# Three-part down projection on eight cores: a second level of Strassen-like halving in part one too, with longer runs of pairs, split casts and a moved load

## What was changed

Part one of down gets a run of five nested pairs (units U_DN+2 to U_DN+11), and part two's run grows from four pairs to five. Since part one has 15 slices, its halves are 8 and 7 slices long: the small products, the sums of weights (small1 to small4) and the sums of h (subform) take the uneven halves, and the spare slice is copied or negated. The formed sums of h for all three parts get new places in memory, and the loads of h for the next part come at the same turns in parts one and two. The casts of one block of down's weights to f16, which run beside the gate and up stage, are cut into halves, and two of them are issued between the weight loads of a pair. The last of three pieces of h's block 12 for part one is issued behind the accumulators' loads of unit UL, and VectorE's form5 comes later in that stretch.

```diff
--- before.py
+++ after.py
@@ -31,7 +31,7 @@
 KC = [15, 14, 14]
 KC0 = [0, 15, 29]
 NST = 1 + len(KC)
-NCAST = len(KC) * DTP
+NCAST = 2 * len(KC) * DTP
 NGU = 2 * JH
 U_DN = NGU + DTP
 NU = U_DN + len(KC) * DTP
@@ -60,11 +60,16 @@
 NNP = 7
 UW = NGU + 2 * NNP
 UA = UW - 2
-RUNS = [range(NGU, UW, 2), range(U_DN + DTP + 2, U_DN + DTP + 10, 2),
+RUNS = [range(NGU, UW, 2), range(U_DN + 2, U_DN + 12, 2), range(U_DN + DTP + 2, U_DN + DTP + 12, 2),
         range(U_DN + 2 * DTP + 2, U_DN + 2 * DTP + 14, 2)]
 PAIRS = [g for run in RUNS for g in run]
 FIRSTS = [run[0] for run in RUNS]
 LASTS = [run[-1] for run in RUNS]
+
+
+def last_of(g):
+
+    return min(x for x in LASTS if x >= g)
 
 
 def pair_before(g):
@@ -188,10 +193,8 @@
 
 HP = 3
 H_CUT = [[(0, 5), (5, 10), (10, n)] for n in KC]
-H_TURN2 = {1: ("F1", 0, 0), 2: ("F1", 0, 1), 4: ("F1", 0, 2), 8: ("F3", 2, 0), 10: ("F3", 2, 1),
-           11: ("F3", 2, 2), 12: ("F4", 3, 0), 13: ("F4", 3, 1), 14: ("F4", 3, 2)}
-H_TURN = {1 + n: (f, block, n % HP) for n, (f, block) in enumerate(
-    x for x in (("F1", 0), ("F4", 3), ("F3", 2)) for _ in range(HP))}
+H_TURN = {1: [("F1", 0, 0)], 2: [("F1", 0, 1)], 4: [("F1", 0, 2)], 10: [("F3", 2, 0)],
+          12: [("F3", 2, 1), ("F4", 3, 0)], 13: [("F3", 2, 2), ("F4", 3, 1)], 14: [("F4", 3, 2)]}
 
 HB = {(j, p): 4 * j + n + 1 for j in range(JH) for n, p in enumerate(BLOCKS)}
 
@@ -243,7 +246,11 @@
 
 def place_of(q, b):
 
-    return 4 if nested(q) and b == 0 and q // 2 % 2 == (1 if q < DTP else 0) else b
+    if not nested(q) or b > 0:
+        return b
+    if q < DTP:
+        return 4 if q // 2 % 2 else b
+    return 4 if (last_of((NGU + q) // 2 * 2) - (NGU + q) // 2 * 2) // 2 % 2 == 0 else b
 
 
 def loads(q, b):
@@ -291,7 +298,7 @@
 
 def second_place(g):
 
-    return g in PAIRS and g >= U_DN and (g - FIRSTS[chunk(g)]) // 2 % 2 == 1
+    return g in PAIRS and g >= U_DN and (last_of(g) - g) // 2 % 2 == 0
 
 
 W_COUNT = {0: 26, 1: 25}
@@ -301,9 +308,9 @@
     W_COUNT[_k] += 1
     W_11[_u] = (_k, 16 * W_COUNT[_k])
 
-SUB_PLACE = [None, {"F2": 1, "F4": 2}, {"F2": 9, "F4": 8}]
+SUB_AT = [{"F4": 119, "F2": 131}, {"F4": 30, "F2": 15}, {"F4": 119, "F2": 133}]
 SUBS = [("F4", "e1"), ("F4", "e0"), ("F4", "e2"), ("F4", "t1"), ("F2", "e1"), ("F2", "e0"), ("F2", "e2"), ("F2", "t1")]
-DS = {(c, f, p): 8 * (c - 1) + n + 1 for c in (1, 2) for n, (f, p) in enumerate(SUBS)}
+DS = {(c, f, p): 8 * c + n + 1 for c in range(3) for n, (f, p) in enumerate(SUBS)}
 
 
 def build_program():
@@ -504,13 +511,21 @@
 
     def sub(c, f, p):
 
-        n = KC[c] // 2
-        o = PLACE0[SUB_PLACE[c][f]] * KB + ("e1", "e0", "e2", "t1").index(p) * n * 256
-        return mem[:, o:o + n * 256]
-
-    def hquarter(c, f, kh, ch):
-        n = KC[c] // 2
-        return hg(c, f, kh * n, n).rearrange("p (k n) -> p k n", n=HT)[:, :, ch * 256:(ch + 1) * 256]
+        hi = KC[c] // 2
+        lo = KC[c] - hi
+        i = ("e1", "e0", "t1", "e2").index(p)
+        at = SUB_AT[c][f]
+        o = at * KB + i * lo * 256
+        if c == 0 and f == "F4" and p == "t1":
+            o = 191 * KB
+        if c == 0 and f == "F4" and p == "e2":
+            o = at * KB + 2 * lo * 256
+        return mem[:, o:o + (hi if p == "e2" else lo) * 256]
+
+    def hquarter(c, f, kh, ch, n=None):
+        lo = (KC[c] + 1) // 2
+        n = n or (KC[c] - lo if kh else lo)
+        return hg(c, f, kh * lo, n).rearrange("p (k n) -> p k n", n=HT)[:, :, ch * 256:(ch + 1) * 256]
 
     def s1_of(u):
         return s1u if 2 <= u < NGU and u % 2 else wsum[:, 0:KH * 128]
@@ -685,11 +700,12 @@
                     a_load(q + 3, 1)
                     a_stored(q - 2, 0)
                     a_stored(q - 1, 0)
-                    h_piece(0, F4, 3, s_h12, 2)
                 a_stored(q + 1, 3)
                 a_load(q + 3, 3)
                 a_stored(q + 1, 2)
                 a_load(q + 3, 2)
+                if m == 6:
+                    h_piece(0, F4, 3, s_h12, 2)
                 if 0 < m and q + 2 < 2 * NNP:
                     a_stored(q + 1, 1)
                     a_load(q + 3, 1)
@@ -706,13 +722,11 @@
                 if 1 <= c < len(KC):
                     if turn(q) == 1:
                         sy.wait_ge(s_mm, MM[U_DN + (c - 1) * DTP - 1, "P4"])
-                    h_turn = H_TURN if c == 1 else H_TURN2
-                    if turn(q) in h_turn:
-                        if c == 2 and turn(q) == 8:
-                            sy.wait_ge(s_mm, MM[LASTS[1] - 2, "A4"])
-                        if c == 2 and turn(q) == 12:
-                            sy.wait_ge(s_mm, MM[LASTS[1], "D4"])
-                        f, block, i = h_turn[turn(q)]
+                    if u == LASTS[c]:
+                        sy.wait_ge(s_mm, MM[u - 2, "A4"])
+                    if u == LASTS[c] + 2:
+                        sy.wait_ge(s_mm, MM[LASTS[c], "D4"])
+                    for f, block, i in H_TURN.get(turn(q), []):
                         h_piece(c, f, block, {0: s_h11, 3: s_h12, 2: s_h22}[block], i)
                 if c < len(KC) and turn(q) == DTP - 1:
                     if c == 0:
@@ -748,8 +762,9 @@
                             ).then_inc(w_in(u, t, h)[0], 16)
 
             def cast_piece(n):
-                c, d = divmod(n, DTP)
-                k0, k1 = KC0[c], KC0[c] + KC[c]
+                c, d = divmod(n // 2, DTP)
+                m = KC[c] // 2
+                k0, k1 = (KC0[c], KC0[c] + m) if n % 2 == 0 else (KC0[c] + m, KC0[c] + KC[c])
                 g.dma_start(dwc[d, :, k0 * 128:k1 * 128],
                             dw[d, 1][:, 1, k0:k1, :].rearrange("p k m -> p (k m)")).then_inc(s_cast, 16)
 
@@ -809,14 +824,17 @@
                 q_load(u, 0, 1)
                 g.wait_ge(s_mm, MM[u - 2, "A4"])
                 q_load(u + 1, 0, 1)
+                i = u // 2 - 2
+                pieces = range(i * NCAST // (JH - 1), (i + 1) * NCAST // (JH - 1))
+                cast_piece(pieces[0])
                 g.wait_ge(s_mm, MM[u - 2, "P7"])
                 q_load(u, 1, 0)
                 g.wait_ge(s_mm, MM[u - 1, "P7"])
                 q_load(u + 1, 1, 0)
+                cast_piece(pieces[1])
                 g.wait_ge(s_mm, MM[u - 2, "D4"])
                 q_load(u + 1, 1, 1)
-                i = u // 2 - 2
-                for n in range(i * NCAST // (JH - 1), (i + 1) * NCAST // (JH - 1)):
+                for n in pieces[2:]:
                     cast_piece(n)
 
             for u in range(NGU + 2, UW + 2, 2):
@@ -853,7 +871,7 @@
             for i in range(2):
                 g.wait_ge(s_ast[i][1], 16 * stores(2 * NNP - 2 + i, 1))
             for u in range(U_DN, NU):
-                if u - 2 - u % 2 not in PAIRS or u < FIRSTS[1]:
+                if u - 2 - u % 2 not in PAIRS:
                     g.wait_ge(s_mm, MM[u - 2, "P1"])
                     g.wait_ge(s_sum, SM[u - 2, "S2"])
                     g.wait_ge(s_sum, SM[u - 2, "S3"])
@@ -928,9 +946,10 @@
                     i.then_inc(s_mm, 1)
 
                 def small(out, w, o, x, start):
-                    for k in range(n // 2):
+                    m = n // 2 if o else n - n // 2
+                    for k in range(m):
                         i = t.matmul(out[:, 0:256], w[:, o + k * 128:o + (k + 1) * 128], x(k),
-                                     start=(start and k == 0), stop=(k == n // 2 - 1), skip_group_check=True)
+                                     start=(start and k == 0), stop=(k == m - 1), skip_group_check=True)
                     i.then_inc(s_mm, 1)
 
                 if p[0] in "AD" and u >= NGU:
@@ -942,8 +961,8 @@
                     cols = lambda a: (lambda k: a[:, k * 256:(k + 1) * 256])
                     raw = lambda kh, ch: (lambda k: qhalf_k(f, kh, ch, k))
                     if down:
-                        raw = lambda kh, ch: (lambda k: hg(c, f, kh * (n // 2) + k, 1)[:, ch * 256:(ch + 1) * 256])
-                    hi = n // 2 * 128
+                        raw = lambda kh, ch: (lambda k: hg(c, f, kh * (n - n // 2) + k, 1)[:, ch * 256:(ch + 1) * 256])
+                    hi = (n - n // 2) * 128
                     first = u == NGU
 
                     def formed(p):
@@ -1261,13 +1280,13 @@
                 v.tensor_sub(wsm(2, n), quad(u, 0, 1, n), wsm(1, n)).then_inc(s_sum, 1)
 
 
-            half = [1024]
-
-            def lo(q):
-                return q[:, 0:half[0]]
-
-            def hi(q):
-                return q[:, half[0]:2 * half[0]]
+            def lo(g, q):
+                n = (kcount(g) + 1) // 2
+                return q[:, 0:n * 128]
+
+            def hi(g, q):
+                n = (kcount(g) + 1) // 2
+                return q[:, n * 128:kcount(g) * 128]
 
             def small1(g, x):
                 wg, wu, w1 = pairw(g, x)
@@ -1301,26 +1320,29 @@
                     v.wait_ge(s_sum, SM[g + 1, "S4"])
                     v.wait_ge(s_mm, MM[g, "E5"])
                     v.wait_ge(s_sum, SM[g, "Es2"])
```

(42 more changed lines are left out.)

## The program it belongs to

```python
def reference(x, weight, bias, gate_w, gate_s, up_w, up_s, down_w, down_s):
    xn = _layernorm(x, axis=-1)                    # x: 4 x 2048 x 4096, f32
    attn = jnp.einsum('bsi,oi->bso', xn, weight) + bias          # 4096 x 4096
    gate = silu(jnp.einsum('bsd,od->bso', xn, gate_w) * gate_s)  # 11008 x 4096, int32
    up = jnp.einsum('bsd,od->bso', xn, up_w) * up_s              # 11008 x 4096
    ffn = jnp.einsum('bsd,od->bso', gate * up, down_w) * down_s  # 4096 x 11008
    return x + attn + ffn
```

## The kernel as it stood

| what | value |
|---|---|
| time, median of 3 | 3442.82 us (3442.04 to 3443.55) |
| the profiled execution | 3444.39 us |
| span of its slowest core | 3442.8 us (cores 3436.3 to 3442.8) |
| granted TensorE clock | 0.998 to 0.999 on all cores |
| TensorE busy | 3397.2 us (99%), 21,218 matmuls |
| VectorE busy | 2483.0 us (72%) |
| chain that ended last | TensorE 95%, DMA 4% |

### Its profile

One profiled execution on the slowest core, in us unless ns is written; L12 is line 12 of the kernel. 1 busy time (PEld: TensorE's weight loads), 2 busy tenths in 40 slices (PEclk: granted clock), 3 DMA queues, 4 the chain that ended last, 5 costly groups with the idle time before them and its releaser, 6 DMA issues.

```text
span 3442.8 us, 63930 instructions; the slowest of 8 cores (3436.3 to 3442.8 us)
## 1 busy us (share of the span) xinstructions
PE 3397.2 (99%) x21218; PEld 2072.8 (60%) x21218; DVE 2483.0 (72%) x3659; ACT 352.4 (10%) x628; POOL 352.7 (10%) x670
## 2 busy tenths in 40 slices
PE   6999999999999999999999999999999999999999
PEld 3566666666666666666666665554444445544554
DVE  7888888888888888888888875565544476547664
ACT  4111111111111111111111100000000000000000
POOL 1111011111111011101111010010000001101000
PEclk9999999999999999999999999999999999999999
DMA  9888887788778877777777789989788778986886
GB/s 167 141 141 141 141 141 139 140 137 147 134 140 144 146 136 136 143 143 143 126 145 138 143 177 198 194 192 212 177 212 200 163 178 195 211 211 155 191 200 146
DMA packets 203742, 556.27 MB, mean 162 GB/s; under 512 B 23200, under 2 KB 45216, under 8 KB 203424
## 3 DMA queue, kind: packets, MB, share of 16 engines
q0 software_dynamic: 92832, 336.11, 61.9%
q1 hardware_dynamic: 77184, 155.24, 13.9%
q10 hardware_dynamic: 33408, 60.83, 4.8%
HBM read 778.06 MB, written 109.05 MB: 258 GB/s over the span
## 4 chain that ended last, share of the span: by engine, by line
PE 95%; DMA 4%; issue 0%; DVE 0%; ACT 0%; POOL 0%; DVEq 0%; ACTq 0%; SPq 0%; POOLq 0%
PE ps L932 35%; PE ps L926 34%; PE ps L921 27%; DMA mem<-xq 1%; DMA mem<-xst 1%; DMA mem<-xf 1%; DMA mem<-gp 1%; DMA yac<-mem 0%; DVE mem L1794 0%; DVE mem L1869 0%; DVE mem L1631 0%; DVE mem L1232 0%; POOL mem L740 0%; DVE mem L1929 0%; DVE mem L1622 0%
## 5 line engine op out<-in xcount | busy, mean ns | idle before, releaser
L926 PE MATMUL ps<-mem 128*128 128x512 f16 x5632 | 1270.8, 380 | 10.5 <-DVE mem L1232 5.5
L932 PE MATMUL ps<-mem 128*128 128x256 f16 x11018 | 1272.1, 273 | 5.8 <-DMA mem<-xst 1.9
L932 PEld LDWEIGHTS ps<-mem 128*128 128x128 f16 x11018 | 1074.8, 98 | 222.1 <-issue 17.3
L921 PE MATMUL ps<-mem 128*128 128x512 f16 x4312 | 943.5, 379 | 0.7 <-DVE mem L1876 0.6
L926 PEld LDWEIGHTS ps<-mem 128*128 128x128 f16 x5632 | 551.7, 98 | 614.3 <-issue 18.8
L921 PEld LDWEIGHTS ps<-mem 128*128 128x128 f16 x4312 | 421.6, 98 | 494.6 <-issue 2.5
L1466 DVE TENSOR_TENSOR mem<-ps,mem 128x256 f32<-128x256 f32 x1008 | 405.6, 419 | 265.5 <-PE ps L932 219.2
L747 POOL DMA_DIRECT2D mem<-up x172 | 90.9, 528 | 1330.3 <-PE ps L932 982.2
L1413 DVE TENSOR_TENSOR mem<-mem 128x2048 f16<-128x2048 f16 x168 | 204.2, 1216 | 0.0
L1247 DVE TENSOR_TENSOR mem<-mem 128x2048 f16<-128x2048 f16 (+2 forms) x150 | 177.9, 1186 | 20.4 <-DVE mem L1232 20.3
L1232 DVE TENSOR_TENSOR mem<-mem 128x2048 f16<-128x2048 f16 (+2 forms) x150 | 177.2, 1182 | 5.9 <-DMA mem<-up 2.7
(11 more groups left out here) (65 smaller groups left out, 1120.3 us busy)
## 6 DMA issues: line engine op xcount, KB each, us to landing
mem<-gp POOLq DMA_DIRECT2D x172, 512.0 KB, 11.1
mem<-up POOLq DMA_DIRECT2D x172, 512.0 KB, 7.7
mem<-xst SPq DMA_DIRECT2D x86, 512.0 KB, 10.0
yac<-mem ACTq DMA_DIRECT2D x168, 256.0 KB, 7.3
mem<-yac SPq DMA_DIRECT2D x168, 256.0 KB, 6.7
mem<-dw POOLq DMA_DIRECT2D x96, 448.0 KB, 7.9
mem<-wt POOLq DMA_DIRECT2D x64, 512.0 KB, 10.1
mem<-dw POOLq DMA_DIRECT2D x48, 480.0 KB, 7.9
```

The costliest lines, as they stand in the source:

```text
L921: i = t.matmul(out, lhs(k), hg(c, f, k, 1), start=(start and k == 0), stop=(k == n - 1), skip_group_check=True)
L926: i = t.matmul(out3, lhs(k), xk(f, k), start=(start and k == 0), stop=(k == n - 1), skip_group_check=True)
L932: i = t.matmul(out[:, 0:256], w[:, o + k * 128:o + (k + 1) * 128], x(k), start=(start and k == 0), stop=(k == n // 2 - 1), skip_group_chec ...
```

## Expected

The prediction took TensorE to bound the kernel in down, by the number and width of its matmuls. Nested pairs (7.6 us) and a removed wait (2.0 us) summed to 9.6 us, giving 3433.2 us, range 3430.5 to 3438.0 us.

## Timing with the edit

About level: a run takes 0.31% less time than it did.

The changed kernel took 3432.07 us, the median of all 8 runs, where the kernel before, run beside it, took 3443.41 us, also the median of 8. The medians of the others are 3431.7 and 3442.8 us; the ratio is 0.9969 with a 95% interval of 0.9960 to 0.9978, so the kernel is faster by about 0.3% (10.7 us). A second session gave 3434.8 us (3434.2 to 3436.1, 6 runs) against 3445.0 us (3443.4 to 3449.2, 23 runs).

The account below looks back on a forecast made before the run.

Parts of the forecast that it names:

- The price of a nested pair: In down: a nested pair of 15 slices saves 1.38 us; part one gives 6.2 us, with part two 7.6 us together.
- No new waits in down: VectorE has room in part one; rival: late loads, casts or sums stall TensorE 10 us in all; slower has chance 0.05.
- The wait at the end of attention: Between attention and down: with h's piece moved behind, TensorE's 2.08 us wait goes and the 1.77 us one stays; counted 2.0 us.
- The casts: Split casts of down's weights, beside gate and up: nothing counted for them.
- The sum: Whole kernel: 7.6 us from the nested pairs plus 2.0 us from the wait make 9.6 us, giving 3433.2 us.

## Afterwards

### Why the prediction was right in direction and size, and where its steps missed

The main cause of the 11 us is that down, the last stage, has fewer columns to multiply. TensorE is busy there but for about 1 us, and down takes 1020.9 us where it took 1028.4 us: 7.5 us of the gain. With the nested pairs of part one alone taken out again, down took 1027.1 us, so 6.1 us are part one's five pairs and 1.4 us part two's fifth. The rest is a shorter stop of TensorE at the end of attention (2.6 us, with what the granted clock lost behind it) and some small terms.

- **The price of a nested pair.** The forecast was 7.6 us in all, 6.2 of them in part one (four pairs at 1.38 us and a last one at half). It is measured at 7.5 and 6.1 us, so this step held. (From the rounded terms that the forecast gave, 45.36 - 32.4 - 11.6, a pair saves 1.36 and not 1.38 us, which changes nothing.) The way to it was to take start-to-start times from one steady stretch of the trace, and not to count columns. Columns alone promise 1.49 us for a pair of 14 slices (28,672 columns less 25,088 make 3,584, at 2.4 GHz), and the trace gives 1.4. The mean length of a matmul in the profile's groups (380 and 273 ns) is of no use for this, because matmuls overlap: one starts every 216 and 109 ns. The Trainium skill, "TensorE: Matmul & The Clock Gate", "Wait — 56ns, not 53.3ns?", states that at full clock each matmul costs about 2.5 ns beyond its columns. This case's trace agrees: from start to start 215.8 ns for 512 columns and 109.2 ns for 256 on average, where the columns alone are 213.3 and 106.7 ns.
- **No new waits in down.** The forecast counted on VectorE, the weight loads and the formed sums of h keeping up with the uneven halves. They did: VectorE's busy time grew from 2483.0 to 2544.0 us, and on the slowest core TensorE's idle time inside down was 1.5 us, where it had been 0.6 us.
- **The wait at the end of attention.** The forecast was that, with the last piece of h issued behind the accumulators' loads, a wait of 2.08 us goes altogether and one of 1.77 us stays, which is worth 2.0 us. This step was wrong in its mechanism. On the core from which the two waits were read, the second one is 2.69 us in the changed kernel and the first 0.54 us. Over the eight cores the mean idle time of TensorE there fell from 3.5 to 2.2 us only. VectorE still waits for the same accumulator load (6.83 us on one core), since that load is 23.9 us on its way with the piece behind and 26.0 us with it ahead. The second half of the gain was not in the forecast at all. Around the longer idle time TensorE's granted clock had fallen to 0.50, that is from 2.4 to 1.2 GHz, on seven of eight cores, where it now falls on one, and the matmuls behind it ran slowly; this had cost about 1.3 us more on average. So the stretch gave 2.6 us, half of it idle time and half of it clock. That 2.0 us came near to this is luck. With h's piece alone put back ahead of the loads, the kernel took 2.8 us more on the slowest core and 3.1 us more as the mean of cores, and the clock fell on all eight cores. That shows that the order of the transfers shortens the wait; that VectorE forms its sum later in the changed kernel does not.
- **The casts.** The forecast counted nothing. With whole casts alone put back the kernel took 0.6 to 0.7 us more, within the scatter of the runs. Waits of TensorE for the transfer of the sums of x, 0.3 to 3.4 us on a core, stand in both kernels with whole casts and in none of the three profiled kernels with split ones. They average 0.3 us with whole casts put back, so something below 1 us may be theirs; it is not shown by the times.
- **The sum.** 6.1 us for part one (5.6 as timed), 1.4 us for part two, 3.1 us for the load and 0.7 us for the casts make 10.8 to 11.3 us, and the whole change is worth 10.9 us as the mean of cores. The agreement is closer than its terms are known: the casts' term is within the scatter, and with the piece put back the stretch at the end of attention is 1.0 us longer than in the kernel before, so some other part of the change costs time there. The forecast of 9.6 us was 1.1 to 1.5 us short. It left out the clock behind the wait (1.3 us), and it counted 2.0 us of idle time where 1.3 us went.

What stays open: the kernel before reached its first small matmul of gate and up 1.5 us sooner in its profiled execution, and about 1.2 us of the 2.2 us gained between there and the end of attention's nested pairs is not explained by the casts. Both rest on one profiled execution of each kernel and nearly cancel. The price that some other part of the change has at the end of attention is open too; VectorE's later sum of h was not put back alone.

### What to carry to other kernels

Where the trace shows TensorE running without a gap, price an exchange of wide matmuls for narrow ones by start-to-start times of both in a steady stretch; here this came within 0.1 us of 7.5 us. A wait of TensorE costs more than its idle time if the granted clock falls with it, so look at the clock in stretches of a few microseconds behind it. Before a stage boundary where the DMA engines are busy all the time, put the loads that are needed first ahead of a big one that is needed later: one piece of 640 KB in the wrong place cost 3 us. Read such a wait on all cores before pricing it, and ask how long the load is on its way: here one core's two waits of 1.77 and 2.08 us stood for single waits of about 3.5 us on most others.

### What the runs showed of the hardware

- The granted clock fell around quite short idle times, and not always. In the stretch at the end of attention, it fell to 0.50 on a core of the kernel before with 3.51 us of idle time, and stayed at 1.00 on another with 3.42 us. With 2.06 us of idle time in all it fell on one core of the kernel with whole casts. Where it fell, TensorE ran at 1.2 GHz for some 3 to 7 us (core 1 of two kernels), and the stretch was 1 to 3 us longer than its idle time explains.
- Issuing a piece of 640 KB behind and not ahead of a load of 256 KB, from one issuer, moved the landing of that load forward by 2.4 us (2375.93 against 2378.30 us, as VectorE saw it on one core), while the DMA share was at 0.96 or above in the windows of both kernels around it.
- An uneven cut into 8 and 7 slices had no price of its own: 43.95 us for a pair of 15 slices against 44.0 us worked out from the start-to-start times of wide and small matmuls.
